# Router products in plain fp32, one per contraction block in 32 array columns each

## The edit

The router's weight is no longer split. It is placed in a zeroed tile of 4 times 32 columns, 8 of each 32 in use, and each contraction block is one fp32 matmul on the unsplit x, in its own 32 columns of the array, writing its own 32 partitions of the bank. The four partial sums are copied out and transposed whole, and VectorE adds them in one reduction, in place of a copy and an addition. In the second half the third A part is issued ahead of the logit transposes.

```diff
-        router = few("router", KD * 2 * E, F32R)
-        logits_t = t_own[0:2 * E, :]
+        router = few("router", KD * PR)
+        logits_t = t_own
...
-        routerv = router.rearrange("p (k c e) -> p k c e", k=KD, c=2)
+        routerv = router.rearrange("p (k c e) -> p k c e", k=KD, c=4)
...
             def logits(h):
                 for k in range(KD):
-                    for c in range(2):
-                        last = nc.tensor.matmul(bank[h][0:2 * E, :], router[:, k * 2 * E:(k + 1) * 2 * E],
-                                                x_split[h][:, c, k, :], start=k == 0 and c == 0,
-                                                stop=k == KD - 1 and c == 1, skip_group_check=True)
+                    last = nc.tensor.matmul(bank[h][quad(k), :], router[:, k * PR:(k + 1) * PR], x_sum[:, k, half(h)],
+                                            start=True, stop=True, skip_group_check=True, tile_position=(0, k * PR))
                 last.then_inc(logits_summed, 1)

             def transpose_logits(h):
+                if h == 0:
+                    pe.wait_ge(const_in, 16)
                 pe.wait_ge(logits_copied, h + 1)
                 for i in range(HB):
-                    last = nc.tensor.transpose(bank[h][:, i * 2 * E:(i + 1) * 2 * E], logits_t[:, i * P:(i + 1) * P],
-                                               ident[0:2 * E, 0:2 * E])
+                    last = nc.tensor.transpose(bank[h][:, i * P:(i + 1) * P], logits_t[:, i * P:(i + 1) * P], ident)
                 last.then_inc(logits_done, 1)
...
                     pe.wait_ge(x0_lo, KD)
-                    pe.wait_ge(router_lo, 1)
+                    pe.wait_ge(router_placed, 1)
                     logits(0)
                 elif k == 2:
-                    pe.wait_ge(const_in, 16)
                     transpose_logits(0)
...
             logits(1)
             h_of(1, 1)
+            h_of(1, 2)
             transpose_logits(1)
-            h_of(1, 2)
             pe.wait_ge(b0_lo, 1)
             experts_out(0)
...
-                nc.scalar.activation(logits_t, bank[h][0:2 * E, :], ACT.Copy).then_inc(logits_copied, 1)
+                nc.scalar.activation(logits_t, bank[h][:], ACT.Copy).then_inc(logits_copied, 1)
...
-                    hi(routerv[:, :, 0, :], router_raw).then_inc(router_hi, 1)
+                    sc.wait_ge(router_zero, 1)
+                    nc.scalar.activation(routerv[:, :, 0, :], router_raw, ACT.Copy).then_inc(router_placed, 1)
...
-                lgp = bank[h][:, 0:HB * 2 * E].rearrange("p (i n) -> p i n", i=HB)
+                by_block = bank[h][:].rearrange("p (i k n) -> p i n k", i=HB, k=KD)
                 ve.wait_ge(logits_done, h + 1)
-                link(v.tensor_copy(lg_part, lgp[:, :, E:2 * E]))
-                link(v.tensor_tensor(lg_rest, lgp[:, :, 0:E], lg_part, ALU.add))
+                link(v.tensor_reduce(lg_rest, by_block[:, :, 0:E, :], AX_X, ALU.add))
...
             v.memset(warm.bitcast(F32), 0.0).then_inc(warm_ready, 1)
+            v.memset(router, 0.0).then_inc(router_zero, 1)
...
-                if k == 1:
-                    ve.wait_ge(router_hi, 1)
-                    lo(routerv[:, :, 1, :], router_raw, routerv[:, :, 0, :]).then_inc(router_lo, 1)
```

More of the change, by code:

```diff
@@ L167, in per_token @@
             return few(name, HB).rearrange("p (i e) -> p i e", i=HB)
-        lg_part, lg, lg_rest = experts("lg_part"), experts("lg"), experts("lg_rest")
+        lg, lg_rest = experts("lg"), experts("lg_rest")
         is_max, first, second, gates = experts("is_max"), experts("first"), experts("second"), experts("gates")
@@ L206, in build @@
             sem(n) for n in ("gates_t_done", "gates_t_copied", "h_done", "hg_done", "hg_hi", "hg_lo"))
-        warm_ready, router_hi, router_lo = sem("warm_ready"), sem("router_hi"), sem("router_lo")
+        warm_ready, router_zero, router_placed = sem("warm_ready"), sem("router_zero"), sem("router_placed")
         step = sem("step")
```

## The program it belongs to

```python
base = jnp.einsum('btd,od->bto', x, W)
logits = jnp.einsum('btd,ed->bte', x, Wr)                 # Wr: 8 x 512
logits = logits + bias[:, None, :]                        # 5.0 on the language's own expert
topw, topi = jax.lax.top_k(logits, 2)
weights = jax.nn.softmax(topw, axis=-1)
gates = jnp.sum(jax.nn.one_hot(topi, E) * weights[..., None], axis=-2)
h = jnp.einsum('btd,erd->bter', x, A)                     # A: 8 experts, rank 16
lora_out = jnp.einsum('bter,bte,eor->bto', h, gates, B)
x = x + base + 2.0 * lora_out
# then: a linear layer with one adapter per sequence, a gated MLP (512 -> 1376 -> 512)
# with adapters, and a last adapter layer, each added to x
```

## Baseline

| | before |
|---|---|
| time, median of 3 runs | 284.48 us (284.11 to 284.56) |
| the profiled execution's own time | 284.6 us |
| its span in the trace | 282.9 us |
| TensorE products busy | 272.7 us (96%), 1333 instructions |
| VectorE busy | 211.0 us (75%) |
| ScalarE busy | 135.7 us (48%) |
| GpSimd busy | 149.8 us (53%) |
| mean granted TensorE clock | 0.997 |

### Its profile

One profiled execution on the slowest core, in us unless ns is written; L12 is line 12 of the kernel. 1 busy time (PEld: TensorE's weight loads), 2 busy tenths in 40 slices (PEclk: granted clock), 3 DMA queues, 4 the chain that ended last, 5 costly groups with the idle time before them and its releaser, 6 DMA issues.

```text
span 282.9 us, 4213 instructions
## 1 busy us (share of the span) xinstructions
PE 272.7 (96%) x1333; PEld 226.6 (80%) x1333; DVE 211.0 (75%) x298; ACT 135.7 (48%) x201; POOL 149.8 (53%) x230
## 2 busy tenths in 40 slices
PE   5999999999999998999999999999999999999993
PEld 4776888888888877888888888888888888888881
DVE  2785897787999699998876887858559459655372
ACT  4753253436379463745555555535275345333232
POOL 0144798276200898798659443308799653444200
PEclk9999999999999999999999999999999999999998
DMA  6965842842025024455334333005962321424003
GB/s 159 391 199 160 204 120 79 222 130 73 2 70 167 0 76 109 139 160 148 92 94 127 112 85 116 3 0 134 240 185 76 111 77 37 111 62 162 0 0 148
DMA packets 18815, 32.41 MB, mean 115 GB/s; under 512 B 5354, under 2 KB 7018, under 8 KB 18410
## 3 DMA queue, kind: packets, MB, share of 16 engines
q1 hardware_dynamic: 17898, 30.65, 37.5%
q0 software_dynamic: 896, 1.51, 2.2%
HBM read 29.53 MB, written 4.85 MB: 121 GB/s over the span
## 4 chain that ended last, share of the span: by engine, by line
PE 57%; DVE 1%; ACT 0%; DVEq 0%; issue 0%
PE bank L425 16%; PE bank L424 16%; PE bank L426 16%; PE bank L436 4%; PE bank L443 4%; DVE x_sum L1147 1%; PE bank L804 1%; DVE xc L1076 0%; ACT xc L821 0%; PE bank L775 0%; PE bank L770 0%; PE bank L810 0%; DVEq L69 0%
## 5 line engine op out<-in xcount | busy, mean ns | idle before, releaser
L1516 POOL TENSOR_TENSOR s<-s,s 128x512 f32<-128x512 f32 x11 | 16.7, 1517 | 50.5 <-ACT s L925 50.5
L1442 POOL TENSOR_TENSOR wraw<-wraw 128x256 f32<-128x256 f32 x33 | 35.5, 1091 | 0.9
L424 PE MATMUL bank<-actv,dns 128*128 128x512 f32 x88 | 34.5, 392 | 0.0
L425 PE MATMUL bank<-actv,dns 128*128 128x512 f32 x88 | 34.5, 392 | 0.0
L426 PE MATMUL bank<-actv,dns 128*128 128x512 f32 x88 | 34.2, 389 | 0.0
L1076 DVE TENSOR_TENSOR dns<-dn_raw,dns 128x512 fp32r<-128x512 f32 x22 | 15.8, 720 | 21.0 <-ACT dns L821 20.9
L821 ACT ACTIVATE dns<-dn_raw 128x512 fp32r<-128x512 f32 x22 | 13.8, 628 | 29.9 <-PE bank L426 22.6
L1076 DVE TENSOR_TENSOR ws<-wraw,ws 128x1792 fp32r<-128x1792 f32 x11 | 24.7, 2247 | 2.3 <-ACT ws L821 2.3
L1490 POOL CAST adn<-adn_raw 128x64 fp32r<-128x64 f32 x22 | 8.9, 403 | 25.4 <-PE bank L436 25.4
L821 ACT ACTIVATE ws<-wraw 128x1792 fp32r<-128x1792 f32 x11 | 18.7, 1697 | 4.9 <-POOL wraw L1442 3.2
L1492 POOL CAST adn<-adn_raw 128x64 fp32r<-128x64 f32 x44 | 20.9, 502 | 0.0
(11 more groups left out here) (189 smaller groups left out, 758.7 us busy)
## 6 DMA issues: line engine op xcount, KB each, us to landing
wraw<-in_w SPq DMA_DIRECT2D x22, 256.0 KB, 2.9
gs_raw<-b_tiles SPq DMA_DIRECT2D x44, 128.0 KB, 2.7
dn_raw<-in_w SPq DMA_DIRECT2D x22, 256.0 KB, 2.7
x_sum<-in_xt SPq DMA_DIRECT2D x8, 256.0 KB, 6.6
out_t<-x_sum SPq DMA_DIRECT2D x8, 256.0 KB, 2.4
b_tiles<-in_l2b SPq DMA_DIRECT2D x8, 176.0 KB
w_raw<-in_w SPq DMA_DIRECT2D x4, 256.0 KB, 6.5
w_raw<-in_w SPq DMA_DIRECT2D x1, 1024.0 KB, 8.9
```

The source lines that it names most:

```text
L424: nc.tensor.matmul(psum, w_hi_, x_hi_, start=start, stop=False, skip_group_check=True)
L425: nc.tensor.matmul(psum, w_hi_, x_lo_, start=False, stop=False, skip_group_check=True)
L1442: return nc.gpsimd.tensor_tensor(out_, a, b, ALU.subtract)
L1516: nc.gpsimd.tensor_tensor(s5, s5, s7, ALU.add).then_inc(s57_done, 1)
```

## On the chip

The kernel needs nearly the same time, 0.42% less.

| | before | after |
|---|---|---|
| time, median of 20 runs each | 284.33 us (283.66 to 285.73) | 283.00 us (281.86 to 285.71) |
| ratio after to before, 95% interval | | 0.9958 [0.9941, 0.9976] |

The change saves about 1.3 us, between 0.7 and 1.7 by the interval. In this set it also spreads the runs: 3.85 us lie between the lowest and the highest of after, 2.07 us of before. The execution that was profiled first took 285.71 us, the slowest of the 20; its span, 284.0 us, is longer than the one of before, and it shows waits that the second trace of the same kernel (282.67 us, span 281.0 us, among the experiments) does not list.

What follows compares the result with a forecast made beforehand. TensorE was taken to bound the stretch, with ScalarE's logits copy holding the second half's transposes and limiting the gain: 284.48 - 0.8 = 283.7 us. The range was 283.3 to 287.1 us.

Steps and rivals of the forecast that it cites:

- the likelier case: Router products: four column parts run at once, about 0.9 us for four; chance 0.5 of faster by over 0.2%.
- however much cheaper the router gets: Second half: experts' products follow at about 28.4 instead of 29.17, so the gain stays 0.8 us.
- the copy's own move: ScalarE's copy of the second half's logits, 27.39 to 27.96, was said to be unable to move much.
- the bound: Second half: ScalarE's logits copy, behind a DMA until 24.86, keeps the transposes at 28.02; gain 0.8 us, forecast 283.7 us.
- a removed wait of 0.40 us: Second half's logit transposes: their wait for ScalarE's copy goes, as the third A part runs before them; 0.40 us.
- VectorE's saved sum: Two saved sums on VectorE, 0.2 us, were said to lie off TensorE's path.
- the predicted loss without overlap: Router products one after another: 1.55 us lost per half, less 0.40 us, 2.7 us slower, 287.2 us; chance of slower 0.31.

## Afterwards

### Why the prediction was right in its direction and wrong in its size

**The main cause.** The four router products of a half run at the same time in four 32-column parts of the array. Their eight records cost TensorE 1.00 us, where the old eight fp32r products cost 1.85 us in the first half and 1.93 us in the second. With the four put into one column part, and so into the same 32 PSUM partitions, the same records took 3.55 us and the kernel 287.64 us, 3.6 us slower than before. So the whole gain hangs on the overlap. Whether the old eight fp32r products would overlap in column parts too was not tried. The prediction had no row to decide whether the parts overlap, took it as the likelier case, and was right there. The Trainium skill, "TensorEngine Tiling (Array Packing)", Key Properties, says that different tiles can run weight loads and products in parallel; the two traces agree, 1.00 against 3.55 us. The same section says that changing the tiling mode drains the engine; the first half's router records start 0.32 to 0.35 us after the product before them, about 0.1 us more than usual. That agrees in kind, though these traces do not show that a drain is the reason. Between the second traces of the two kernels TensorE gains (26.66 - 10.23) - (25.40 - 10.43) = 1.46 us from the second contraction block to the second half's A part: about 0.67 us a half at the router's products rather than 0.9, and 0.11 us at the first half's logit transposes.

**The step that failed.** The prediction gave 0.8 us "however much cheaper the router gets", because ScalarE's copy of the second half's logits could not move much; it put a move of this copy at nothing. In the one trace at hand ScalarE was held by a DMA, the gather of the next layer's adapter rows, until 24.86 us, and so the copy stood at 27.39. That was taken for a property of the kernel, and it was one run's landing. In the six later traces in which it kept its place in the order, the split of these rows began at 22.78, 23.35, 23.38, 23.42, 23.80 and 25.56 us. When it begins at 22.78, as in a second trace of the changed kernel, ScalarE's copy of the gates waits for TensorE's gate transposes and no longer for the gather, and these come earlier as the first half's router gets cheaper: the copy of the logits stands at 26.14, and the experts' products start at 27.19. A second trace of the unchanged kernel has the copy at 26.74 and the products at 28.52, 1.33 us later.

The two traces divide this gain: the gate transposes start 0.60 us earlier (23.54, not 24.14), the logit transposes 0.59 us (26.77, not 27.36), and the other 0.74 us lie behind these, where the A part no longer stands. So the prediction's 0.8 us was near the truth for the moved A part, and the copy's own move, which it put at nothing, was worth 0.59 us. This move follows the gate transposes: from their start to that of the logit transposes lie 3.22 to 3.23 us in both traces, and also with the new products in the old order and with the split of the rows put later; in the trace that the prediction had, with its late gather, they are 3.56 us. The medians of the 20 runs differ by 1.33 us as well (284.33 and 283.00 us); that the figures agree so closely is partly chance, as the two traced runs differ by 1.01 us. The time fell below the range, whose low end, 283.3 us, lies 0.4 us under the forecast that the bound gave. Its upper end, 287.1 us, was under the 287.2 us that the prediction itself gave for products that do not overlap.

**The bound exists, though, in some runs.** In the slowest of 20 executions of the changed kernel (285.71 us) the rows came at 25.56, TensorE waited 1.37 us for the copy, and the experts' products started at 29.12, with nothing gained. In this run about 1.0 us more were lost against the trace of before between 38 and 93 us (TensorE goes from 0.1 to 1.1 us behind it), which no experiment followed. Of the 1.93 us by which the experts' products start later here than in the second trace of the same kernel, 0.55 us lie ahead of the gate transposes, where TensorE waited 0.49 us for VectorE, and the rest behind them, with the gather. A late gather hides the gain, which fits the wider spread of the changed kernel (3.85 us against 2.07 us); that it makes all of this spread was not shown, and in a later set five runs of the changed kernel lie within 0.5 us (282.56 to 283.05 us).

**The order of the A parts.** The prediction counted a removed wait of 0.40 us for it. Most of that wait, too, came from the late gather: the second trace of the unchanged kernel lists none, and its starts leave room for 0.15 us. With the order changed and the old products kept, the kernel took 284.06 us, ratio 1.0006 [0.9989, 1.0022]: no gain. With the new products and the old order it took 283.39 us, and TensorE waited 0.74 us ahead of the transposes; with both, 282.78 us on the same chip. From the start of ScalarE's copy of the gates to that of the logit transposes lie 2.6 us in every trace where this chain held the transposes, both second traces among them. The old router and one A part filled them to 0.15 us; the new router needs a second A part, and leaves 0.2 us. So the order gives nothing that can be measured, the products 0.7 us and both together 1.3 us.

**What was right beside that.** TensorE bounds the stage, and what it saves reaches the end. VectorE's saved sum lies off the path: two operations of 0.19 us became one of 0.29 us, which saves 0.1 us a half and not 0.2, and neither second trace lists a wait of TensorE for the first half's gates. The price of 0.87 us for a plain fp32 product holds (3.55 us for four in one column part), and so the predicted loss without overlap, 2.7 us, had the right sign and was short by 0.9 us. It took off 0.40 us for a wait that an early gather does not leave, and it put the loss at 1.55 us a half, where the records alone cost 1.70 and 1.62 us more than the old ones.

**Moving the gather's consumer did not help.** With the split of the gathered rows put behind the logits copy on ScalarE, and later on VectorE, the kernel took 285.76 us, ratio 1.0057 [1.0041, 1.0072]. The experts' products started at 27.28, no earlier than in an ordinary run, and VectorE's gates for the second half were late: one operation lasted 2.67 us instead of 0.21 beside GpSimd's casts, and TensorE waited 3.10 us in that trace. Behind the wait the granted clock stood at 0.50 from 39.5 to 42 us, and five products took 2.27 us from start to start (40.31 to 42.58) where they usually take 1.15. The cause of the long operation stays open, as the same operation ran beside the same casts in 0.21 us without that move.

### What to carry to other kernels

Where a stationary operand is only a few columns wide and the partial sums can be added elsewhere, put independent contraction blocks in separate column parts; check in the trace that their records lie on top of each other. When work shrinks ahead of a fixed chain on other engines, look for the hole that it opens and move independent products into it: neither half of such a change may show its worth alone. Before a wait in one trace is used as a bound, ask whether what ended it is a DMA, and look at a second execution.

### What the runs showed of the hardware

- Eight fp32 records of 128 x 32 weights by 512 columns took 1.00 us in four column parts and 3.55 us in one, so four plain fp32 products cost little more than one alone (0.87 us, from two products with 128 x 128 weights at the end of the unchanged kernel).
- The moment at which the eight gathered blocks could be used moved over 2.8 us between executions (22.78 to 25.56 us). The first issue of the gather on GpSimd explains this in part at most: it moved from 12.80 to 13.95 us in the two traces of the changed kernel, and in the first trace of the unchanged kernel an issue at 12.86 us could be used at 24.86 us only.
- A VectorE operation on 128 x 32 elements with two SBUF operands lasted 2.67 us instead of 0.21 us, from 31.87 to 34.54, beside twelve GpSimd casts from 31.82 to 34.72. The Trainium skill, "SBUF — State Buffer", SBUF: two separate sides, says that such an operation and a GpSimd operation that reads SBUF exclude each other for a whole instruction. The trace agrees in kind; that one operation stayed out for the whole row of casts is more than one instruction, and in the second trace of the changed kernel the same operation ran beside the same casts in 0.21 us.
- After TensorE had waited 3.10 us, its granted clock stood at 0.50 (the lower level, 1.2 GHz) from 39.5 to 42 us, and its products of 512 columns started 0.42 to 0.58 us apart instead of 0.23 us; at 43 us the clock was 1.00 again.
